# Attention in a two-layer recurrent MoE kernel: the causal mask as a bf16 product on TensorE, the softmax normalisation on ScalarE, and new orders for the engines

## The edit

The four mask additions of a block leave DVE. Each score product is left open, and a second product, of a bf16 identity with the bf16 mask, accumulates onto its diagonal 128x128 piece; two bf16 copies of the constants are made once. The normalisation of the probabilities by the reciprocal sums goes from four DVE multiplications to four ACT activations with a scale for each row; the reciprocal stays on DVE as its own step, `b_rsum`. The lists of steps of all five engines are new. The code:

```diff
+        ident16, causal16 = sb("ident16", [P, P], BF16), sb("causal16", [P, P], BF16)
...
             def scores_of(o, t):
-                return matmul(o, rot[:, 0, tok(t)], rot[:, 2, tok(0, t + 1)], start=True, stop=True)
+                matmul(o, rot[:, 0, tok(t)], rot[:, 2, tok(0, t + 1)], start=True, stop=False)
+                return matmul(o[:, tok(t)], ident16[:], causal16[:], start=False, stop=True)
...
+            def b_pn(b):
+                act.wait_ge(rsum_done, upto(rsum_done, b, 1))
+                for t in range(NT):
+                    activation(prob[:, PROB[t]], prob[:, PROB[t]], ACT.Identity, scale=rsum[:, t:t + 1]
+                               ).then_inc(prob_normed, 1)
...
+                nc.vector.tensor_copy(ident16[:], ident).then_inc(masks16_set, 1)
+                nc.vector.tensor_copy(causal16[:], causal).then_inc(masks16_set, 1)
...
-            def mask_and_max(b, t, k):
+            def highest(b, t):
                 o = score_bank(b, t)
-                TT(o[:, tok(t)], o[:, tok(t)], causal, ALU.add).then_inc(masked_done, 1)
-                dve.wait_ge(masked_done, upto(masked_done, b, k + 1))
                 reduce_max(smax[:, t:t + 1], o, axis=AX.X).then_inc(max_done, 1)
...
-            def b_pn(b):
+            def b_rsum(b):
                 dve.wait_ge(prob_done, upto(prob_done, b, NT))
+                dve.wait_ge(prob_normed, upto(prob_normed, b, 0))
                 nc.vector.reciprocal(rsum, ssum).then_inc(rsum_done, 1)
-                dve.wait_ge(rsum_done, upto(rsum_done, b, 1))
-                for t in range(NT):
-                    nc.vector.tensor_scalar_mul(prob[:, PROB[t]], prob[:, PROB[t]], rsum[:, t:t + 1]
-                                                ).then_inc(prob_normed, 1)
```

The end of PE's list, from the last tile of layer 0 (`m_down`) on; in both, four blocks (`b_xt`) begin behind it:

```diff
-        m_down.1 m_down.0 t_st.5 b_sd.6 b_s1.3 b_s02.2 b_s3.4 b_u0.7 b_u1.1 b_ur0.0 b_u2.5 b_u3.3 b_ur1.2 b_xt.4
-        b_pt0.7 b_pt1.1 b_pt2.4 b_d0 b_pv.0 b_d1
...
-        b_xt.6 b_v.25 b_q.3 b_qs.7 b_k.0 b_ks.1 b_gt.4 b_su0.6 b_su1.2 b_s1.5 b_s02.3 b_s3.7 b_sd.4 b_u0.0 b_u1.6
-        b_ur0.1 b_u2.2 b_u3.5 b_ur1.3 b_pt0.7 b_pt1.0 b_pt2.6 b_d0 b_pv.1 b_d1 c_u4.2 c_u5.7 c_ur2.5 c_u6.0 c_u7.6
-        c_ur3.3 c_d2 c_d3 c_out.1
+        m_down.1 m_down.5 b_v.02 b_q.1 b_qs.5 b_ks.7 b_su1.0 b_su0.2 b_gt.4 c_d2 b_k.1 b_sd.2 c_d3 b_s1.5 b_s02.4
+        b_s3.0 c_out.1 t_st.6 b_u0.7 b_u1.3 b_ur0.1 b_u2.5 b_u3.4 b_ur1.0 b_pt0.7 b_pt1.6 b_pt2.3 b_pv.1 b_d0
...
+        b_xt.4 b_d1 b_pv.2 b_q.6 b_v.50 b_qs.1 b_ks.7 b_su1.4 b_su0.2 b_gt.6 b_k.5 c_u4.0 c_u5.1 c_ur2.2 c_u6.6
+        c_u7.5 c_ur3.4 b_sd.7 b_s1.0 b_s02.1 b_s3.2 c_d2 b_u0.6 b_u1.5 b_ur0.4 c_d3 b_pt0.0 b_pt1.1 b_pt2.2 b_d0
+        b_u2.6 b_u3.5 b_ur1.4 c_u4.0 c_u5.1 c_ur2.2 b_pv.3 b_d1 c_out.6 c_u6.5 c_u7.4 c_ur3.0 c_d2 c_d3 c_out.1
```

More of the change, by code:

```diff
@@ new lines @@
+        m_down.0 m_down.3 m_down.5 m_xt.6 m_xt.2 m_xt.1 m_up.4 m_up.0 m_up.7 r_up.35 m_down.6 m_down.2 m_down.1
+        m_xt.4 m_xt.0 m_up.7 m_xt.3 m_up.5 m_up.6 s_up0.21 m_down.4 m_down.0 m_down.3 m_xt.7 m_xt.5 m_xt.6 m_up.4
+        m_up.0 m_up.3 a_xt.7 s_up1.52 a_logits.6 m_down.7 m_down.5 m_down.4 m_xt.0 m_xt.3 m_xt.6 m_up.7 m_up.5 m_up.1
+        s_down.4 m_up.0 m_down.2 m_down.3 m_down.6 m_down.4 m_xt.7 m_xt.5 m_xt.1 m_up.2 m_up.0 m_down.3 r_up.64
+        m_down.7 m_up.5 m_up.1 s_up0.23 m_down.0 m_down.6 s_up1.47 g_count.5 a_xt.1 a_logits.2 s_up1.06 s_down.4
@@ new lines @@
+        s_up0.15 r_up.23 s_down.7 t_st.4 a_xt.1 a_logits.0 s_up0.52 s_up1.63 b_xt.7 b_v.41 b_q.0 b_qs.5 b_ks.6
+        b_su1.2 b_su0.7 b_k.3 b_gt.0 t_st.5 s_down.4 b_sd.1 b_s1.7 b_s02.3 b_s3.2 r_up.60 b_xt.4 b_u0.5 b_u1.6
+        b_ur0.0 b_u2.7 b_u3.3 b_pt0.2 b_pt1.5 b_pt2.6 b_ur1.0 b_pv.2 b_d0 b_q.5 b_v.64 b_d1 b_qs.7 b_ks.3 b_su1.2
+        b_gt.0 b_su0.5 b_k.6 c_u4.4 c_u5.7 c_ur2.0 c_u6.5 c_u7.2 c_ur3.6 b_sd.3 a_xt.4 c_d2 b_s1.7 b_s02.0 b_s3.5
+        c_d3 a_logits.2 m_xt.6 m_xt.4 m_xt.1 m_xt.6 b_u0.4 m_up.1 b_u1.4 b_ur0.6 b_u2.4 b_u3.2 b_ur1.6 b_d0 m_xt.4
@@ new lines @@
+        m_up.2 b_d1 m_down.6 c_out.4 m_xt.1 m_up.7 m_up.4 m_up.0 c_u4.5 c_u5.6 b_pt0.1 b_pt1.5 b_pt2.1 m_up.5 b_pv.1
+        c_ur2.6 c_u6.1 m_down.2 m_down.7 m_down.6 m_down.4 m_down.2 m_xt.0 m_xt.7 m_xt.5 m_xt.6 m_up.4 m_xt.2 c_u7.0
+        c_ur3.7 c_d2 r_up.56 m_down.1 m_up.2 c_d3 m_xt.0 m_up.4 m_up.7 m_up.5 m_up.6 s_up0.10 s_up1.31 m_down.2
+        m_down.4 m_down.7 m_down.5 m_down.3 m_xt.6 c_out.2 m_xt.4 m_xt.7 m_xt.5 m_up.3 m_xt.6 a_xt.4 g_count.7 m_up.5
+        m_up.2 a_logits.0 m_up.6 m_up.1 m_down.4 m_down.0 m_down.3 m_down.5 m_xt.2 m_xt.6 m_xt.4 m_xt.0 m_up.3
@@ new lines @@
+        s_down.5 s_up1.26 m_up.4 m_down.0 m_down.7 m_xt.5 m_xt.1 m_up.3 m_up.0 m_down.7 m_xt.5 m_up.1 m_down.4
+        m_down.7 m_xt.3 m_xt.5 r_up.04 m_down.7 m_up.3 m_xt.5 m_up.1 s_up0.04 m_up.7 a_xt.5 m_down.0 m_down.2 m_xt.3
+        m_xt.1 m_up.4 a_logits.0 m_up.2 m_up.6 m_down.3 m_down.5 m_down.1 m_xt.0 m_xt.7 m_xt.4 m_up.2 s_down.3
+        m_down.5 m_down.1 m_xt.0 m_up.7 m_xt.4 m_up.6 m_down.2 m_xt.3 m_up.5 m_down.1 m_up.0 m_down.4 r_up.72
+        m_down.3 m_up.6 m_xt.5 m_xt.1 m_up.4 s_up0.07 m_xt.2 m_up.3 m_down.5 m_down.1 a_xt.0 m_xt.6 m_up.4 a_logits.7
@@ new lines @@
+        m_up.5 m_up.1 m_down.2 m_down.0 m_down.6 s_up1.73 m_xt.4 m_xt.5 m_xt.2 m_up.0 m_down.6 m_xt.4 m_xt.5 m_up.1
+        r_up.72 m_down.6 m_down.4 s_down.5 m_xt.3 m_up.0 m_xt.1 m_up.7 m_up.2 m_down.6 m_xt.4 a_xt.5 m_up.3
+        a_logits.1 m_up.0 m_down.6 m_down.4 m_down.5 m_down.7 m_xt.1 m_xt.2 m_xt.3 m_up.6 m_xt.0 m_up.4 s_up0.57
+        s_up1.12 m_down.3 m_down.0 m_xt.5 m_up.6 m_xt.4 m_up.1 t_st.3 m_up.0 s_down.5 m_up.4 m_up.7 r_up.25 g_count.2
+        m_down.6 m_down.1 m_down.5 m_down.0 m_down.6 m_xt.4 m_xt.1 m_xt.7 m_xt.5 m_up.0 m_xt.3 s_up0.64 m_up.1
@@ new lines @@
+        m_down.7 m_xt.5 m_up.3 m_up.6 s_up1.07 b_xt.5 m_down.1 m_down.3 b_v.06 b_q.5 b_qs.1 b_ks.3 b_su1.0 b_su0.6
+        b_gt.5 b_k.6 t_st.1 m_down.5 a_xt.0 b_sd.6 b_s1.5 b_s02.3 b_s3.0 a_logits.1 m_xt.1 m_xt.1 m_up.1 b_u0.5
+        b_u1.3 b_ur0.0 b_u2.5 b_pt0.3 b_pt1.0 b_pt2.3 b_d0 b_u3.0 b_ur1.3 b_pv.5 b_d1 b_xt.0 m_down.3 c_u4.5 b_v.14
+        b_q.0 b_qs.3 b_ks.7 b_su1.5 b_gt.1 b_su0.4 b_k.0 c_u5.3 c_ur2.1 c_u6.4 c_u7.5 b_sd.0 c_ur3.3 b_s1.1 b_s02.7
+        b_s3.4 m_xt.5 m_up.3 m_xt.5 c_d2 b_u0.5 c_d3 b_u1.5 b_ur0.5 b_u2.6 b_u3.5 b_d0 b_ur1.6 m_up.5 m_down.3
@@ new lines @@
+        c_out.1 m_xt.7 s_down.1 b_d1 b_pt0.4 b_pt1.6 b_pt2.3 m_up.7 t_st.1 m_up.4 b_pv.6 m_down.5 m_xt.3 m_up.2
+        m_up.6 m_up.5 m_down.3 m_down.7 m_down.4 m_down.2 m_down.3 m_xt.6 m_xt.7 m_xt.5 m_xt.4 m_up.2 m_xt.1 c_u4.3
+        c_u5.6 c_ur2.7 c_u6.5 c_u7.4 c_ur3.1 m_up.3 m_down.6 m_xt.2 m_up.7 m_down.6 m_up.2 b_xt.3 m_down.5 m_down.4
+        b_v.72 b_q.3 b_qs.6 b_ks.5 b_su1.4 b_su0.1 b_gt.7 b_k.2 m_xt.1 m_xt.3 r_up.67 b_sd.4 b_s1.2 b_s02.1 b_s3.5
+        m_up.3 a_xt.6 m_xt.7 c_d2 c_d3 a_logits.6 b_u0.2 m_up.1 b_u1.5 b_ur0.2 b_u2.5 b_pt0.2 b_d0 b_pt1.5 b_pt2.6
@@ new lines @@
+        b_u3.7 b_ur1.2 b_pv.3 b_d1 m_down.0 m_down.1 c_out.5 s_up0.67 s_up1.23 m_xt.0 t_st.1 m_up.5 m_xt.6 m_up.2
+        m_up.0 m_down.6 m_down.5 m_xt.2 m_xt.7 m_up.6 m_down.5 s_down.3 m_xt.2 m_up.7 c_u4.0 c_u5.1 c_ur2.5 m_down.3
+        m_down.2 m_xt.6 c_u6.0 c_u7.7 c_ur3.1 m_up.3 b_xt.2 m_xt.6 m_up.5 b_v.02 b_q.3 b_qs.7 b_ks.1 b_su1.0 b_gt.2
+        b_su0.6 b_k.3 m_down.2 m_down.7 m_xt.5 m_up.6 b_sd.3 b_s1.0 b_s02.1 b_s3.2 m_down.7 m_xt.5 m_up.6 r_up.75
+        c_d2 c_d3 b_u0.0 b_u1.6 b_ur0.1 b_u2.2 b_u3.0 b_pt0.6 b_d0 b_pt1.1 b_pt2.2 b_ur1.6 m_down.0 s_up0.75 s_up1.12
@@ new lines @@
+        b_d1 b_pv.4 c_out.6 m_xt.0 m_up.7 m_xt.5 m_up.1 s_down.4 t_st.0 m_up.2 m_down.5 m_down.6 m_xt.4 m_down.7
+        m_xt.1 m_up.5 m_xt.2 m_up.6 m_up.4 c_u4.0 c_u5.7 c_ur2.1 m_down.2 m_down.5 m_down.0 m_xt.6 m_xt.7 c_u6.4
+        c_u7.2 c_ur3.5 b_xt.0 m_up.6 b_v.71 b_q.0 b_qs.4 b_ks.2 b_su1.7 b_gt.1 c_d2 b_su0.0 b_k.1 m_down.4 m_xt.6
+        m_up.0 b_sd.1 c_d3 m_down.7 m_xt.2 m_up.4 b_s1.5 b_s02.0 b_s3.6 m_down.3 c_out.7 m_xt.2 r_up.43 b_u0.2 b_u1.5
+        b_ur0.0 b_u2.7 b_u3.6 b_ur1.2 b_pt0.5 b_pt1.0 b_d0 b_pt2.7 m_up.5 b_pv.0 b_d1 m_xt.6 t_st.7 m_up.2 m_up.4
@@ new lines @@
+        g_count.3 m_up.0 m_down.6 m_down.5 m_xt.2 m_xt.6 m_up.5 m_up.2 c_u4.6 c_u5.3 c_ur2.6 m_down.4 m_down.3 m_xt.0
+        m_xt.4 m_down.5 m_down.3 m_xt.0 m_up.4 m_xt.2 c_u6.5 c_u7.3 c_ur3.0 m_up.2 m_up.6 c_d2 m_down.5 m_down.4
+        m_down.2 m_xt.3 m_xt.6 m_up.5 m_xt.4 m_up.2 m_up.7 m_down.0 m_down.3 c_d3 m_down.6 m_xt.4 m_xt.5 m_up.2
+        m_xt.0 m_up.7 m_up.3 b_xt.1 m_down.6 m_down.4 b_v.50 b_q.2 b_qs.7 b_ks.3 b_su1.1 b_gt.6 b_su0.4 b_k.5 c_out.0
+        m_down.2 m_xt.7 m_xt.6 m_up.4 b_sd.5 b_s1.1 b_s02.3 b_s3.2 t_st.7 m_down.6 m_xt.0 m_up.4 m_xt.6 m_up.0 b_u0.1
@@ new lines @@
+        b_u1.3 b_ur0.7 b_u2.2 b_u3.1 b_ur1.3 m_up.6 m_down.4 b_pt0.7 b_d0 b_pt1.2 b_pt2.4 b_d1 b_pv.1 b_xt.7 m_down.0
+        m_down.3 b_v.62 b_q.4 b_qs.1 b_ks.7 b_su1.0 b_gt.3 b_su0.6 b_k.2 c_u4.4 c_u5.1 c_ur2.3 c_u6.6 c_u7.2 c_ur3.0
```

(109 more changed lines are left out.)

331 lines of the change are left out of this document (86 added, 245 removed).

## The program it belongs to

```python
Q = rope_rotate(x @ Wq + bq)
K = rope_rotate(x @ Wk + bk)
V = x @ Wv + bv
A = jnp.einsum('btc,bsc->bts', Q, K) / jnp.sqrt(jnp.float32(C))   # C = 128
A = jnp.where(causal, A, -jnp.inf)
P = jax.nn.softmax(A, axis=-1)
out = jnp.einsum('bts,bsc->btc', P, V)
return out @ Wo + bo
```

## The kernel as it stood

| what | value |
|---|---|
| time, median of 3 runs | 953.22 us (952.18 to 954.83) |
| the profiled execution | 949.89 us, span 948.1 us |
| PE busy | 800.5 us (84%), mean granted clock 0.932 |
| DVE busy | 688.7 us (73%) |
| ACT busy | 595.8 us (63%) |
| POOL busy | 343.7 us (36%) |
| DMA | 175.15 MB, 185 GB/s in the mean |

### Profiler output for the unedited kernel

One profiled execution on the slowest core, in us unless ns is written; L12 is line 12 of the kernel. 1 busy time (PEld: TensorE's weight loads), 2 busy tenths in 40 slices (PEclk: granted clock), 3 DMA queues, 4 the chain that ended last, 5 costly groups with the idle time before them and its releaser, 6 DMA issues.

```text
span 948.1 us, 17290 instructions
## 1 busy us (share of the span) xinstructions
PE 800.5 (84%) x4278; PEld 543.7 (57%) x4278; DVE 688.7 (73%) x1861; ACT 595.8 (63%) x1331; POOL 343.7 (36%) x329
## 2 busy tenths in 40 slices
...
GB/s 315 177 219 198 226 130 194 165 81 204 208 269 278 231 270 239 141 193 164 235 190 213 182 137 191 226 221 179 202 238 219 209 202 127 112 90 101 102 17 95
DMA packets 135905, 175.15 MB, mean 185 GB/s; under 512 B 16640, under 2 KB 83200, under 8 KB 135808
## 3 DMA queue, kind: packets, MB, share of 16 engines
...
## 4 chain that ended last, share of the span: by engine, by line
PE 33%; DVE 9%; ACT 7%; issue 5%; DMA 5%; POOL 1%; SPq 1%; DVEq 0%; ACTq 0%; POOLq 0%
PE bank L853 6%; PE bank L815 5%; PE bank L977 3%; PE bank L827 3%; PE bank L943 3%; DMA gates<-gate_scratch 3%; ACT relu L1160 3%; PE bank L931 2%; PE bank L879 2%; DVE routed_in L1497 2%; PE bank L884 1%; PE bank L954 1%; PE bank L917 1%; POOL yg L1566 1%; DVE top L1460 1%
## 5 line engine op out<-in xcount | busy, mean ns | idle before, releaser
L815 PE MATMUL bank<-xg,w_tile 128*128 128x128 f32 x1304 | 171.0, 280 | 20.6 <-DMA w_tile<-weights 8.8
L815 PEld LDWEIGHTS bank<-xg,w_tile 128*128 128x128 f32 x1304 | 157.7, 193 | 37.9 <-issue 23.0
L1552 POOL DMA_INDIRECT xs<-xn,index x128 | 132.0, 1031 | 99.8 <-DVE expert_of L1348 63.0
L1566 POOL DMA_INDIRECT yg<-ys,index x128 | 129.0, 1008 | 74.3 <-DMA ys<-y_tile 34.2
L1581 POOL TENSOR_TENSOR rstd<-var,minus_half 128x4 f32<-128x4 f32 x32 | 37.9, 1183 | 313.0 <-DVE var L1219 312.7
L1160 ACT ACTIVATE relu<-bank 128x512 bf16<-128x512 f32 x192 | 107.6, 604 | 21.9 <-DVE hid L1504 12.1
L1504 DVE TENSOR_TENSOR hid<-relu 128x512 bf16<-128x512 bf16 x192 | 80.8, 432 | 48.9 <-ACT relu L1160 45.0
L1078 ACT ACTIVATE hid_m<-bank 128x256 f32<-128x256 f32 x163 | 61.0, 386 | 79.8 <-PE bank L815 78.6
L1392 DVE TENSOR_TENSOR hid_m<-hid_m,bank 128x256 f32<-128x256 f32 x163 | 63.3, 416 | 55.9 <-ACT hid_m L1078 55.7
L827 PEld LDWEIGHTS bank<-w_tile,hid_m 128*128 128x128 f32 x652 | 84.1, 194 | 20.9 <-issue 16.6
L827 PE MATMUL bank<-w_tile,hid_m 128*128 128x128 f32 x652 | 92.3, 281 | 3.4 <-DVE hid_m L1392 2.0
...
## 6 DMA issues: line engine op xcount, KB each, us to landing
w_tile<-weights SPq DMA_DIRECT2D x163, 384.0 KB
gates<-gate_scratch SPq DMA_DIRECT2D x128, 256.0 KB, 4.4
xs_tile<-xs SPq DMA_DIRECT2D x163, 64.0 KB
ys<-y_tile SPq DMA_DIRECT2D x163, 64.0 KB, 3.9
...
```

Of the source, the lines that this page charges most:

```text
L815: last = matmul(z[:, c * SLOTS:(c + 1) * SLOTS], w_tile[:, r, c * P:(c + 1) * P], xg[:, j % XG_RING], start=True, stop=True)
L1552: nc.gpsimd.indirect_dma_start(out=xs_dram[g % 2], out_offset=bass.IndirectOffsetOnAxis(ap=at, axis=0), in_=xn0[:, b % XN, n, :], in_offse ...
L1566: nc.gpsimd.indirect_dma_start(out=yg[:, b % 2, c, n, :], out_offset=None, in_=ys_dram[g % 2][0:rows], in_offset=bass.IndirectOffsetOnAxis ...
```

## A guess before measuring

PE was taken to set the pace while layer-0 tiles remain, and waits between engines in each block's softmax afterwards. 7.5 us gained at the end less 3 us lost before gave about 4.5 us gained: 948 us, range 937 to 958.

## Timing with the edit

New time over old: 1.0084, so slower.

| | before | after |
|---|---|---|
| time, median of 4 runs | 952.70 us (951.63 to 954.83) | 961.12 us (960.18 to 961.59) |
| ratio, 95% interval | | 1.0084 (1.0065 to 1.0104) |
| span of the profiled execution | 948.1 us | 959.8 us |

A forecast was written before the change was run, and what follows sets the result against it.

The forecast's parts named there:

- a chance of 0.57 for faster: Whole kernel: faster by over 0.3% 0.57, within 0.3% 0.21, slower by over 0.3% 0.22.
- takes somewhat longer on ACT but frees DVE: Last blocks' softmax: normalisation somewhat longer on ACT, but DVE freed for gated inputs PE awaits; within 1.5 us per block.
- at most 0.53 us for each activation: ACT, every block: four normalising activations of at most 0.53 us each, about 2.1 us per block.
- 1.5 us gained in each of five last blocks: Behind the last layer-0 tile: shorter chain from scores to normalised probabilities, 1.5 us for each of five blocks, 7.5 us.
- The relief of DVE that the prediction counted on: DVE loses four masks and four normalisations, 2.8 us per block, 45 us in all, freeing it for gated inputs.
- Four masks off the path at the end: Last five blocks: masks leave the chain from scores to probabilities, 1.2 us per block, PE putting back about 0.4 us.
- 3 us lost in the others: Eleven earlier blocks: PE pays 4 to 12 us, perhaps two thirds hidden by its idle 9% and DVE's earlier results.
- The mask products' price on PE: PE, every block: four bf16 products of 128 columns, 0.10 to 0.28 us each, 0.4 to 1.1 us per block.
- The strongest way to the other side: Mask products cost PE the full 0.28 us, unhidden while tiles remain: 12 us lost against 7.5 gained, about 958 us.
- move whole waits about, several us either way: Step lists of all engines: the new lists shift whole waits, several us in either direction.

## Looking back

### Why the prediction was wrong

Forecast were 948 us, with a range of 937 to 958, and a chance of 0.57 for faster. The kernel went from 952.7 to 961.1 us, a ratio of 1.0084 (1.0065 to 1.0104). The main cause is the normalisation on ScalarE: the changed kernel with the normalisation alone put back on VectorE takes 0.9973 (0.9941 to 1.0006) of the time before, so that it costs 1.1 points, or about 11 us, in the new lists. The new lists cost 0.6 points by themselves (1.0060 with the old code in them), and the mask product gains 0.9 points from there. Taken in this order, the three steps lead to the result: 0.6 less 0.9 plus 1.1 is 0.8. With the normalisation moved before the mask they are 0.6 plus 0.8 less 0.5. (The interval of the lists' 0.6 runs from 0.2 to 1.0.)

Point by point:

- **The step that failed: that the normalisation "takes somewhat longer on ACT but frees DVE", and so gains.** The size was nearly right (at most 0.53 us for each activation was forecast, 0.56 us was measured). But of the 1.5 us gained in each of five last blocks only about 0.8 come from the masks (1.2 less 0.4), so that some 0.7 us were credited to the normalisation, and for the other eleven blocks the sum has no term for it at all. With the normalisation alone moved and the lists of before kept, the time rose by 3.6% (1.0359, 1.0300 to 1.0418). That is 34 us, or 2.1 us for each of 16 blocks, against 2.2 us of added activations, which raised ACT's busy time by 1.7 us a block (595.8 to 623.6 us in all; consecutive ones overlap). An experiment that cut these activations to 8 columns, with their place in the list and their wait for the reciprocal left as they were, fell back to 1.0019. The same cut in the changed kernel gave 0.9840. So it is ACT's time that costs, not mainly its stop for the reciprocal. The cut kernel in the lists of before also shows DVE relieved of 20 us (688.7 to 668.8) without a gain; whether the stop that was left ate that gain is open.

- **Why ACT's time was dear at 63% busy.** ACT stands between PE and DVE in every expert: PE's product goes through a relu on ACT to the square on DVE and back to PE. ACT runs its list in order, and the exponentials with the normalisation come just when the block's relus are due. One block near the end, in the changed kernel (start us, duration us, engine, line, operation):

```profile
880.61 0.69 ACT L1141 ACTIVATE prob<-bank,top 128x512 f32<-128x512 f32 x1
...
881.27 0.61 ACT L1170 ACTIVATE relu<-bank 128x512 bf16<-128x512 f32 x1
...
882.12 0.17 DVE L1491 RECIPROCAL top<-top 128x4 f32<-128x4 f32 x1
882.21 0.39 DVE L1511 TENSOR_TENSOR hid<-relu 128x512 bf16<-128x512 bf16 x1
...
882.33 1.92 ACT L1147 ACTIVATE prob<-prob,top 128x128 f32<-128x128 f32 x4 [0.45 <-DVE top L1491]
...
884.15 0.57 ACT L1170 ACTIVATE relu<-bank 128x512 bf16<-128x512 f32 x1
...
884.39 0.88 PE L935 MATMUL bank<-const,prob 128*128 128x128 f32 x3 [0.56 <-ACT prob L1147]
```

ACT does one relu at 881.3 and the next at 884.2 us; in between stand a gap of 0.45 us and 1.92 us of normalisation. The same block in the new lists with the mask on PE and the normalisation on DVE:

```profile
867.87 0.69 ACT L1137 ACTIVATE prob<-bank,top 128x512 f32<-128x512 f32 x1
...
868.53 1.09 ACT L1160 ACTIVATE relu<-bank 128x512 bf16<-128x512 f32 x2
...
869.39 0.17 DVE L1480 RECIPROCAL top<-top 128x4 f32<-128x4 f32 x1
...
869.59 1.27 DVE L1483 TENSOR_SCALAR prob<-prob,top 128x128 f32<-128x128 f32 x4
...
870.78 0.42 DVE L1504 TENSOR_TENSOR hid<-relu 128x512 bf16<-128x512 bf16 x1
...
871.01 2.24 PE L931 MATMUL bank<-const,prob 128*128 128x128 f32 x10 [0.25 <-DVE prob L1483]
```

ACT went from the exponentials to two relus at once, and the normalisation took 1.27 us on DVE. Counted from the end of the last exponential, PE's transposes begin 2.5 us later with the normalisation on DVE and 3.1 us later with it on ACT. The relief of DVE that the prediction counted on is there as well: the first square begins 0.9 us after the exponentials instead of 2.2. But the second relu begins 2.9 us after them instead of about 0.5. Over the whole kernel DVE's waits for relus are 32 us with the normalisation on DVE (new lists, mask on PE), 55 us with it on ACT, and 33 us with it on ACT cut to 8 columns, where DVE's work is that of the changed kernel (650.5 and 650.6 us). The Trainium skill, in "Perfetto Trace Analysis", section "Optimizing Scalar/DVE Operations", says that offloading work from DVE to ScalarE may make sense if DVE is saturated. Here DVE was 73% busy and not saturated, and the move lost, which agrees with the condition in that sentence. How the price divides between late relus and the longer path of the block's own softmax is shown only in part, since the cut takes away both. In the lists of before, the executions with the whole and with the cut activations lie 25.6 us apart in span (980.1 and 954.5 us): 8.3 us of it are longer products on PE and 17.3 us are PE's idle time, of which 8.6 us are waits of the transposes for the normalisation itself (10.8 and 2.2 us). In the new lists the transposes wait no longer for the normalisation on ACT than on DVE (8.5 and 9.2 us), but 13.5 us for relus, where it was 1.5.

- **Four masks off the path at the end: right in sign, and the whole gain larger than forecast.** After PE's price, 0.6 points were gained by the mask alone in the lists of before (0.9941, 0.9910 to 0.9972) and 0.9 in the new lists, 6 to 8 us. The forecast counted 1.2 us less 0.4 for each of the five last blocks, 4 us, and 3 us lost in the others. In which blocks the gain arose was not measured.

- **The mask products' price on PE: the work was right, the price was not.** Forecast were 0.4 to 1.1 us of PE's work a block, 6 to 18 us in all, with 3 us lost while tiles remain. In the new lists PE's busy time was 800.8 us with the old code and 808.8 us in the changed kernel, yet the mask on PE lowered the time, clearly so with the normalisation on DVE in either set of lists. The strongest way to the other side that the prediction named, that these products would cost 12 us, would have given 958 us; the measured 961.1 lies near it, and for another reason.

- **The new lists "move whole waits about, several us either way": right in size.** They cost 0.6% with the old code. With them the last tile's product began at 779.4 us (mask on PE, normalisation on DVE) instead of 793.8 us, and the part behind it was 166 us long instead of 154. In the profiled executions the normalisation on ACT then put 9 us ahead of that product, where the prediction had no term for it, and 5 us behind it (788.6 us, and 171). The lists suit the new code better than the old ones did: both parts of the code in the lists of before take 1.0312. The range reached 5 us above the time before, which left no room for lists and ACT to cost at once.
